# The second layer's projection inside the first layer's attention block, with shared buffers and first loads issued ahead

**Trace summary.** One profiled execution on the slowest core, in us unless ns is written; L12 is line 12 of the kernel. 1 busy time (PEld: TensorE's weight loads), 2 busy tenths in 40 slices (PEclk: granted clock), 3 DMA queues, 4 the chain that ended last, 5 costly groups with the idle time before them and its releaser, 6 DMA issues.

```text
span 2476.6 us, 104924 instructions
## 1 busy us (share of the span) xinstructions
PE 2329.6 (94%) x49481; PEld 2317.2 (94%) x49481; DVE 2211.8 (89%) x2223; ACT 2177.4 (88%) x1663; POOL 39.2 (2%) x25
## 2 busy tenths in 40 slices
PE   4999999999999999479999899999999999999996
PEld 4999999999999999479999899999999999999996
DVE  7999898988889897678999899999999998899997
ACT  6998888888888886289999999998999999999994
POOL 0000000000000000000000000000000000000001
PEclk7999999999999999789999999999999999999998
DMA  6899999999999996275777667675677766676663
GB/s 232 333 375 385 372 389 363 394 367 382 377 370 383 379 377 242 85 231 180 230 227 229 184 220 235 208 232 197 212 218 227 226 210 203 206 232 231 212 223 138
DMA packets 369007, 663.59 MB, mean 268 GB/s; under 512 B 63616, under 2 KB 326592, under 8 KB 349120
## 3 DMA queue, kind: packets, MB, share of 16 engines
q1 hardware_dynamic: 368576, 656.89, 75.1%
HBM read 578.03 MB, written 78.81 MB: 265 GB/s over the span
## 4 chain that ended last, share of the span: by engine, by line
PE 35%; ACT 10%; DVE 6%; issue 5%; DMA 1%; POOL 0%; POOLq 0%; SPq 0%; DVEq 0%
PE l_bank L1165 18%; PE l_bank L1162 9%; ACT l_mask L936 9%; PE l_bank L1155 4%; PE l_bank L1158 4%; DVE l_mask L1008 3%; DVE l_mask L1017 2%; DMA l_edge<-edge_bytes 1%; ACT l_values L947 1%; DVE l_neg L1025 0%; DVE l_rest L998 0%; ACT l_values L942 0%; DVE l_sums L1035 0%; POOL l_rstd L1129 0%; DMA l_s_rows<-score_rows 0%
## 5 line engine op out<-in xcount | busy, mean ns | idle before, releaser
L936 ACT ACTIVATE l_mask<-l_s_rows,l_t_neg 128x2048 int8<-128x2048 f32 x660 | 1260.8, 1991 | 25.8 <-PE l_bank L1165 22.8
L1162 PE MATMUL l_bank<-l_values,l_edge 128*128 128x66 f16 x12288 | 1099.1, 193 | 36.2 <-DVE l_mask L1017 17.1
L1162 PEld LDWEIGHTS l_bank<-l_values,l_edge 128*128 128x128 fp8e4 x12288 | 1084.2, 98 | 38.0 <-DVE l_mask L1017 23.4
L1165 PE MATMUL l_bank<-l_values,l_mask 128*128 128x132 f16 x12288 | 1101.9, 222 | 4.6 <-issue 4.2
L1165 PEld LDWEIGHTS l_bank<-l_values,l_mask 128*128 128x128 fp8e4 x12288 | 1087.8, 97 | 7.9 <-issue 7.6
L732 PE MATMUL l_bank<-l_values,l_mask 128*128 128x129 f16 x8192 | 930.6, 220 | 29.2 <-DVE l_neg L604 28.6
L732 PE MATMUL l_bank<-l_values,l_neg 128*128 128x129 f16 x8192 | 930.4, 220 | 0.0
L1017 DVE SCALAR_TENSOR_TENSOR l_mask<-l_mask,l_edge 128x2048 int32<-128x2048 int32 x256 | 586.1, 2289 | 95.2 <-ACT l_mask L936 36.5
L732 PEld LDWEIGHTS l_bank<-l_values,l_mask 128*128 128x128 fp8e3 (+1 forms) x8192 | 633.0, 98 | 31.9 <-DVE l_neg L604 30.9
L508 ACT ACTIVATE l_mask<-l_s_rows,l_t_neg 128x1024 int8<-128x1024 f32 x512 | 546.0, 1138 | 106.6 <-PE l_bank L732 106.6
L732 PEld LDWEIGHTS l_bank<-l_values,l_neg 128*128 128x128 fp8e3 (+1 forms) x8192 | 633.5, 98 | 0.0
(11 more groups left out here) (82 smaller groups left out, 635.2 us busy)
## 6 DMA issues: line engine op xcount, KB each, us to landing
l_adj_sb<-adj SPq DMA_DIRECT2D x128, 2048.0 KB, 11.1
l_edge<-edge_bytes SPq DMA_DIRECT2D x512, 512.0 KB, 4.8
edge_bytes<-l_next_edge SPq DMA_DIRECT2D x128, 512.0 KB, 5.7
l_s_rows<-score_rows SPq DMA_DIRECT2D x16, 1024.0 KB, 8.2
l_feat_t<-x_t SPq DMA_DIRECT2D x8, 512.0 KB, 6.6
l_s_rows<-score_rows SPq DMA_DIRECT2D x8, 512.0 KB, 11.2
l_x_sb<-x SPq DMA_DIRECT2D x8, 512.0 KB, 10.7
x<-l_x_sb SPq DMA_DIRECT2D x8, 512.0 KB, 12.7
```

The costliest lines, as they stand in the source:

```text
L936: last = nc.scalar.activation(tile_of(mask[g % MASKS], t), row_of(p), ACT.Sign, bias=bias_of(g, t), scale=-1.0)
L1162: nc.tensor.matmul(banks[b][:, below_at:below_at + C], lhs(edges), below, start=begin and within == 0, stop=False, skip_group_check=True)
L1165: last = nc.tensor.matmul(banks[b][:, below_at:above_at + C], lhs(pos), both, start=False, stop=end, skip_group_check=True)
```

**Timings so far.**

| | before |
|---|---|
| median of 3 runs | 2476.76 us (2473.65 to 2477.15) |
| the profiled execution | 2478.34 us, span 2476.6 us |
| mean granted TensorE clock | 0.978 |
| TensorE matmul busy | 2329.6 us, 94% |
| VectorE busy | 2211.8 us, 89% |
| ScalarE busy | 2177.4 us, 88% |
| GpSimd busy | 39.2 us, 2% |
| read and written | 578.03 MB and 78.81 MB |

**Reference program.**

```python
# layer 0: one head
Wh = X @ Ws
e = leaky_relu(Wh @ a[:d] + (Wh @ a[d:]).T, 0.2)
e = where(A > 0, e, -9e15)
x = layernorm(x + softmax(e, axis=1) @ Wh)
# layer 1: four heads of 32
h = (x @ W.T).reshape(n, 4, 32)
e = leaky_relu(e_src[:, None, :] + e_dst[None, :, :], 0.2)
e = where(adj == 0, -inf, e)          # softmax over the neighbours
x = layernorm(x + einsum('ijh,jhd->ihd', softmax(e, axis=1), h))
```

**Modification.** The two layers now share one set of buffers for values, adjacency slots, score rows, identity and projection weights. The first layer's projection block also issues the first three adjacency loads and loads and prepares the second layer's projection weights. The second layer's projection block is gone: each finished slab of the first layer's output but the last is loaded back into a slot during the last blocks, and transposes, projection and scores run at the end of the first layer's attention block, two groups of four tiles in turn (VectorE copies the even group's transposes, ScalarE the odd one's), with the last slab's closing steps between them on VectorE. There the values of four heads are kept by one instruction and their maximum taken by one, where four did it. The first four blocks' edges and the first score rows of layer two are loaded before its block begins. In layer one's opening, ScalarE now finds the first edges ahead of the first compares. In layer two, the lift of a later head's quarter moves from the fifth to the sixth block after the split's beginning. Masks and edges of layer two lie in the shared slots.

```diff
--- before.py
+++ after.py
+class Shared:
+
+
+    def __init__(self, nc, keep, ctx, layers, tiles):
+        sb = lambda s, shape, dt: ctx.enter_context(nc.sbuf_tensor(s, shape, dt))
+        sem = lambda s: keep.enter_context(nc.semaphore(s))
+        first, heads = layers
+        per_layer = lambda L: L.sweeps * L.sweep_heads * tiles
+        self.values = sb("values", [P, tiles * first.row_stride], FP16)
+        self.slots = [sb(f"slots{i}", [P, JB * first.slab], I32) for i in range(ADJS)]
+        self.spare = sb("spare", [P, 2 * (tiles // GROUPS) * first.width], FP32)
+        self.rows = sb("rows", [P, 2 * first.slab], FP32)
+        self.ident = sb("ident", [P, P], FP32)
+        self.proj = sb("proj", [P, P + 2 * heads.heads], FP32)
+        self.all_sum = sb("all_sum", [P, first.width], FP32)
...
+        n = per_layer(heads)
+        heads.place(self.values[:, :], self.spare[:, 0:n], self.spare[:, n:3 * n],
+                    self.spare[:, 3 * n:5 * n], tiles)
+        self.adj_in = [sem(f"adj_in{i}") for i in range(ADJS)]
+        self.edge_in = [sem(f"edge_in{i}") for i in range(EDGES)]
+        self.rows_in = [sem(f"rows_in{i}") for i in range(2)]
 
 
...
+            sp.dma_start(att_sb[:, :], att).then_inc(weights_in, 16)
+            for g in range(0, groups, 2):
+                sp.dma_start(feat_t[:, g * gw:(g + 2) * gw],
+                             x_t[:, g * gw:(g + 2) * gw]).then_inc(feat_in[g // 2], 16)
+            src = adj.rearrange("(p c) r n -> p c r n", c=nb)
+            for g in range(OPENING_ADJS):
+                sp.dma_start(shared.slots[g][:, :], src[0, g, :, :]).then_inc(shared.adj_in[g], 16)
+            sp.dma_start(next_sb[:, 0:P], proj1).then_inc(next_in, 16)
+            sp.dma_start(next_t_sb[:, :], proj1_t).then_inc(next_in, 16)
+            sp.wait_ge(att_zero, 1)
+            d = P // H
+            for k in range(2):
+                for h in range(H):
+                    sp.dma_start(next_att[h * d:(h + 1) * d, k * H + h:k * H + h + 1],
+                                 att1[k][h]).then_inc(next_in, 16)
+            sp.wait_ge(rows_ready, 1)
+            sp.dma_start(score_row_dram.rearrange("h (t p) -> (h t) p", p=P),
+                         row_sb[0:tiles, :]).then_inc(rows_stored, 16)
+            sp.wait_ge(rows_stored, 16)
...
+        feat_t = [floats(neg[0])[:, k * JB * P:(k + 1) * JB * P] for k in range(2)]
+        scores = floats(mask[0])[:, 0:2 * pairs].rearrange("p (c t) -> p c t", c=2 * H)
+        row_sb = floats(mask[0])[:, 2 * pairs:3 * pairs].rearrange("p (r q) -> p r q", q=P)
...
+            def stage(k):
+                sp.wait_ge(y_stored, 16 * (k + 1))
+                sp.dma_start(staged(k), row_tiles(x1, k)).then_inc(slabs_in[k], 16)
+
+            def load_first_edges():
+                strips_of = heads.slab // STRIP
+                edge_src = edge_bytes.rearrange("(s k c) p (t r) -> s c k p t r", k=strips_of, c=nb,
+                                                t=JB)
+                for g in range(EDGES):
+                    to_slot = first_edges(shared, last_slots, heads, g)
+                    to_strip = to_slot.rearrange("p (t k r) -> p k t r", t=JB, r=STRIP)
+                    for strip in range(strips_of):
+                        sp.dma_start(to_strip[:, strip], edge_src[0, g, strip]
+                                     ).then_inc(shared.edge_in[g], 16)
+
             load_rows(0)
-            for g in range(OPENING_ADJS):
-                load_adj(g)
             load_residual(0)
...
+                if g == blocks - 4:
+                    for k in range(4):
+                        stage(k)
+                if g == blocks - 3:
+                    for k in range(4, passes - 2):
+                        stage(k)
+                if g == blocks - 2:
+                    load_residual(passes - 1)
+                    stage(passes - 2)
             for i in range(STORES):
                 sp.wait_ge(edge_stored[i], 16 * len(range(i, blocks, STORES)))
+            load_first_edges()
+            store(passes - 1)
+            sp.wait_ge(rows_ready, 1)
+            row_pairs = next_row_dram.rearrange("h (t p) -> (h t) p", p=P)
+            for r in range(row_blocks):
+                sp.dma_start(row_pairs[r * P:(r + 1) * P, :], row_sb[:, r, :]
+                             ).then_inc(rows_stored, 16)
+            sp.wait_ge(rows_stored, 16 * row_blocks)
+            sp.dma_start(shared.rows[:, :], next_row_dram[0:1, 0:heads.slab]
+                         .partition_broadcast(P).rearrange("p a n -> p (a n)")
+                         ).then_inc(shared.rows_in[0], 16)
+            sp.wait_ge(y_stored, 16 * passes)
 
...
+            find_edges(0)
             high(0)
             compare(0)
             lift(0)
-            find_edges(0)
...
+            def keep_values(g):
+                act.wait_ge(val_done, g + 1)
+                nc.scalar.activation(heads.kept(g * JB, (g + 1) * JB),
+                                     val_ps[g % 2][:, :, 0:P].rearrange("p t (s w) -> p s t w", s=H),
+                                     ACT.Copy).then_inc(val_kept, 1)
+                nc.scalar.activation(
+                    scores[:, :, g * JB:(g + 1) * JB].rearrange("p c t -> p t c"),
+                    val_ps[g % 2][:, :, P:P + 2 * H], ACT.Copy).then_inc(scores_ready, 1)
+
+            for g in range(tiles // JB):
+                if g % 2 == 0:
+                    act.wait_ge(tr_done, g + 2)
+                    nc.scalar.activation(feat_t[1], tr_ps[1], ACT.Copy).then_inc(feat_odd, 1)
+                keep_values(g)
+            act.wait_ge(rows_done, 1)
+            nc.scalar.activation(row_sb[:, :, :],
+                                 row_ps[:, 0:pairs].rearrange("p (r q) -> p r q", q=P),
+                                 ACT.Copy).then_inc(rows_ready, 1)
...
-            for c in range(nb):
-                finish_step(passes - 1, c)
+            groups = tiles // JB
+
+            def copy_feat(g):
+                dve.wait_ge(tr_done, g + 1)
+                nc.vector.tensor_copy(feat_t[0], tr_ps[0]).then_inc(feat_even, 1)
+
+            def largest(g):
+                dve.wait_ge(val_kept, g + 1)
+                nc.vector.tensor_reduce(val_max[:, g:g + 1], heads.kept(g * JB, (g + 1) * JB),
+                                        AX.XYZ, ALU.max, apply_absolute_value=True
+                                        ).then_inc(val_max_ready, 1)
+
+            for g in range(groups):
+                if g % 2 == 0:
+                    copy_feat(g)
+                finish_step(passes - 1, g + 2)
+                largest(g)
...
+            def transpose(g):
+                slab = g * JB // IT
+                if slab < passes - 1:
+                    pe.wait_ge(slabs_in[slab], 16)
+                else:
+                    pe.wait_ge(y_ready, passes)
+                if g < 2:
+                    pe.wait_ge(bank_out, (passes - 1) * IT + g + 1)
+                elif g % 2 == 0:
+                    pe.wait_ge(feat_even, g // 2)
+                else:
+                    pe.wait_ge(feat_odd, g // 2)
+                for t in range(JB):
+                    last = nc.tensor.transpose(tr_ps[g % 2][:, t * P:(t + 1) * P],
+                                               feature_tile(g * JB + t), shared.ident[:, :])
+                last.then_inc(tr_done, 1)
+
+            groups = tiles // JB
+            transpose(0)
+            for g in range(groups):
+                if g + 1 < groups:
+                    transpose(g + 1)
+                if g % 2 == 0:
+                    pe.wait_ge(feat_even, g // 2 + 1)
+                else:
+                    pe.wait_ge(feat_odd, g // 2 + 1)
+                if g < 2:
+                    pe.wait_ge(bank_out, (passes - 1) * IT + 4 + 2 * g)
+                else:
+                    pe.wait_ge(scores_ready, g - 1)
+                for t in range(JB):
+                    last = nc.tensor.matmul(val_ps[g % 2][:, t, 0:P + 2 * H],
+                                            feat_t[g % 2][:, t * P:(t + 1) * P],
+                                            shared.proj[:, :], start=True, stop=True)
+                last.then_inc(val_done, 1)
+            pe.wait_ge(scores_ready, groups)
+            pe.wait_ge(bank_out, passes * IT)
+            s_flat = scores[:, 0:H, :].rearrange("p h t -> p (h t)")
+            for r in range(row_blocks):
+                last = nc.tensor.transpose(row_ps[:, r * P:(r + 1) * P],
+                                           s_flat[:, r * P:(r + 1) * P], shared.ident[:, :])
+            last.then_inc(rows_done, 1)
+
+    return last_slots
+
+
+def first_edges(shared, last_slots, heads, g):
+
+    words = JB * heads.slab // 4
+    half = shared.slots[last_slots[2 + g // 2]][:, g % 2 * words:(g % 2 + 1) * words]
+    return half.bitcast(I8)
+
+
...
-                    lift(s, q)
+                    if s == 0:
+                        lift(s, q)
```

(175 more changed lines are left out.)

179 lines of the change are left out of this document (89 added, 90 removed).

**Effect.** New time over old: 0.984, so faster.

| | before | after |
|---|---|---|
| median | 2476.95 us (2473.65 to 2480.53, 4 runs) | 2437.28 us (2434.79 to 2440.04, 4 runs) |
| the profiled execution | 2478.34 us, span 2476.6 us | 2440.04 us, span 2438.3 us |
| ratio after to before | | 0.984 (0.9821 to 0.9859) |
| mean granted TensorE clock | 0.978 | 0.986 |
| TensorE matmul, VectorE, ScalarE busy | 2329.6, 2211.8, 2177.4 us | 2322.8, 2203.1, 2177.8 us |

A forecast was written before the change was run, and what follows sets the result against it. The prediction took TensorE to bound nearly all of the kernel (2329.6 us busy of 2476.6), with gains only where it idles: 2476.8 - 15 - 4 - 8 - 1 = 2449 us, between 2437 and 2461.

The forecast's parts named there:

- the three places: Where TensorE stands idle: between the layers (-15 us), the start of layer one (-4), ScalarE's waits in splitting passes (-8).
- the lift: Layer two's splitting passes: ScalarE's waits for the remainder, three a pass in three passes, go one block later; -8 us.
- one window of 35 us: Splitting passes: TensorE was busy 31.5 of 35 us there, at a granted clock of 0.95.
- Between the layers: From layer one's last eviction to layer two's first aggregation matmul, 72.5 us before; terms -22, +9 and -2, together -15.
- a wait gone: Between the layers: the wait until the first transpose at 1014.25 goes, slabs staged and weights there; about -22 us.
- a slower projection: Projection loop between the layers: eight pairs at about 5 us, 40 us instead of 31, also carrying closing steps; +9.
- earlier loads: Between the layers: edges already loaded and score rows asked for earlier give -2 us.
- The opening: Start of layer one: adjacency lands early, but the score row queues behind 6 MB and the compares follow it; -4 us.
- Loads in place when layer two opens: Opening of layer two: loads already in place there give -1 us.
- The fear that the later lift would starve TensorE: Splitting passes: TensorE waits for split values a few times each; part of the 2485 us slower case, chance 0.03 for slower.

**Why the prediction was right, and where its sum was off.**

The forecast was 2449 us (2437 to 2461), and the kernel took 2437.28 us. The direction and the three places (between the layers, the opening of layer one, the passes that split a later head's values) were right. The range just held, by 0.3 us, which is luck: nearly all of the 11.7 us missing belong to one term, the lift.

- **The main cause: ScalarE's wait before the lift.** In the passes in which the values of a later head are split, ScalarE came to the lift before VectorE had made the remainder. With that lift alone moved one block later, the old kernel took 2456.24 us instead of 2478.79, 22.6 us less; with it alone put back, the new kernel took 2457.34 us instead of 2437.28, 20.1 us more. It is about half of the 39.7 us. The prediction saw the wait but gave its removal 8 us, without a working. It read the longest wait, 3.2 us, as one of three alike; they are 2.2, 3.2 and 2.2 us, 7.6 a pass. The step that failed is the size of this term: the three passes became 17.6 us shorter in the old kernel and 18.5 in the changed one.
- **Why 8 us was too little.** The prediction held that TensorE bounds nearly all of the kernel, and set beside the wait one window of 35 us, in which TensorE was idle for 3.5. TensorE had more idle time, at the turn to the next pass. Its waits from 1316 to 1424 us before and from 1297 to 1405 us after, that is, in pass 3 and the beginning of pass 4 (engine, line, what it waited for, us in total, times, longest):

```profile
PE l_bank L1162 <- DVE l_sums L1035: 4.6, 2, 2.3
PE l_bank L1155 <- issue: 3.5, 1, 3.5
...
PE l_bank L1330 <- DVE l_sums L1203: 1.6, 1, 1.6
PE l_bank L1323 <- issue: 1.1, 1, 1.1
```

  That is 8.1 us and then 2.7, 5.4 us less for a pass that became 5.7 us shorter. On ScalarE it is seen at once: 85.3 us of work and 7.6 us of waits in a pass of 92.9 us, then 86 us of work and a wait of 0.9 in 87.2. About three quarters of the waits' time came back (5.9 us of 7.6 a pass, by the run with the lift alone); the rest went into that new wait and into other work that now falls in the pass.
- **It was the wait, not the load of the block.** With the lift moved two blocks instead of one, to a place with three compares and the next high part, the passes stayed at 87.2 to 87.3 us.
- **The clock was a companion in these passes.** Before the change the granted clock fell from 1.00 (2.4 GHz) to 0.50 (1.2 GHz) five times in or right behind them, after TensorE had stood idle; after the change no fall is left there. But with the lift put back, one splitting pass at a mean clock of 0.96 and one at 1.00 took 93.1 us each. What the falls cost in the passes behind them was not tested.
- **Between the layers: forecast -15 us, measured -17.1.** The forecast was a wait gone, a slower projection and earlier loads. The wait before the first transpose went (22.6 us to -0.6, forecast -22). The projection, from the first transpose to the score rows' own, went from 32.4 to 40.1 us (forecast +9, measured +7.7), because VectorE took the maximum of an odd group before it copied the next even one. With only that copy put first, the stretch took 29.8 us and the kernel 2422.74 us. From there to the first matmul of layer two it was 17.5 us and became 15.9 (forecast -2).
- **The opening: forecast -4 us, measured -4.4 at the end of layer one.** The reason given was that the score row has to pass behind the 6 MB of adjacency. Its landing took 5.8 us instead of 1.8, and the attention block began 1.8 us later (30.67 to 32.48); the last 0.7 us of that SyncE waited for TensorE, which prepared the second layer's weights from 0.1 KB loads that came in late as well. Yet the first matmul was 6.3 us earlier, since VectorE found its first edges at 34.8 us instead of 40.5. Part of that was lost again by the second block: the adjacency load issued behind it came 4.7 us earlier (61.77 to 57.10). With the old opening in the new kernel the first matmul was at 52.8 us and layer one ended 6.0 us later.
- **Loads in place when layer two opens: forecast -1 us, measured none.** Layer two's first pass took 90.5 us with and without them; its first masking follows ScalarE's first compares, not the edges.
- **The fear that the later lift would starve TensorE did not come true.** Within pass 3 TensorE waited 1.1 us instead of 3.5.

The Trainium skill, "Perfetto Trace Analysis", section "Optimization Strategy", holds that the most-contended engine can change between regimes of one kernel and that gaps are looked for within a regime. This trace agrees in part: ScalarE is busy 88% of the whole span before the change and in 85.95 of 87 us of a splitting pass after it. TensorE is marked busy for 85.89 us of the same window, so busy time does not name one engine there; that ScalarE's waits set the old length is shown by the runs that moved the lift alone.

```profile
1297.00:1384.00 87.00, 85.89 (x2071) 85.77 (x2068) 84.46 (x68) 85.95 (x58) 0.00 (x0) 1.00 0.70 217
```

(The window of pass 3 of the kernel after; the first busy time is TensorE's, the fourth ScalarE's.)

Left open: which engine limits a splitting pass now, what made up the 4 us beyond the loop in the run with the copy first, and how far the other passes' scatter of 1 to 4 us between profiles is the change's doing.

**What to carry to other kernels.**

Price a wait over its whole stage, and over the stage's turn to the next, not in one window. Every engine's work and waits add up to the stage's length, so the sum alone proves nothing. Find the wait behind which the other engines' waits stand (here VectorE's and TensorE's stood behind ScalarE's), and ask how busy each engine would be without it: that bounds the gain (here 7.6 us of waits a pass gave 5.9). An in-order engine that waits for another's product is best given that product one slot later, if nobody needs it sooner. When a loop alternates two buffers, put the copy that feeds the next matmul ahead of the reductions that only close the last one.

**What the runs showed of the hardware.**

- Small transfers issued behind large ones in the same queue landed late: the 32 KB store of the score row landed after 1.8 us without the adjacency loads ahead of it and after 5.8 us with them. The loads of 0.1 KB issued right behind those 6 MB took 20.8 us; with the old opening, behind the 4 MB of features alone, they took 7.6. Rows of the transfer view of 5 to 35 us, kernel after (KB each, median us to landing):

```profile
slots<-adj SPq DMA_DIRECT2D x3, 2048.0 KB, 18.1
...
project_next_att<-att_src SPq DMA_DIRECT2D x4, 0.1 KB, 20.8
...
score_rows<-project_row_sb SPq DMA_DIRECT2D x1, 32.0 KB, 5.8
```

  The same two of the changed kernel with the old opening:

```profile
project_next_att<-att_src SPq DMA_DIRECT2D x4, 0.1 KB, 7.6
...
score_rows<-project_row_sb SPq DMA_DIRECT2D x1, 32.0 KB, 1.8
```

- A fall of the clock cost a little less than half of its length. In two windows of the kernel before, TensorE had the same mix of 66 and 132 column matmuls, at 1.00 and at 0.50, and no wait:

```profile
1300.00:1304.00 4.00, 4.00 (x95) 4.00 (x93) 3.29 (x3) 4.00 (x3) 0.00 (x0) 1.00 0.94 282
...
1423.00:1426.40 3.40, 3.40 (x46) 3.40 (x44) 3.40 (x4) 2.50 (x2) 0.00 (x0) 0.50 0.02 5
```

  The counts in these rows include matmuls that were under way at the window's edges, so the pace is taken from starts in the timeline. Eight pairs took 0.70 us at 1.00, seven pairs 1.16 us at 0.50:

```profile
1300.85 0.19 PE L1162 MATMUL l_bank<-l_values,l_edge 128*128 128x66 f16 x1
...
1301.55 0.19 PE L1162 MATMUL l_bank<-l_values,l_edge 128*128 128x66 f16 x1
...
1423.42 0.26 PE L1162 MATMUL l_bank<-l_values,l_edge 128*128 128x66 f16 x1
...
1424.58 0.26 PE L1162 MATMUL l_bank<-l_values,l_edge 128*128 128x66 f16 x1
```

  So a pair took 0.088 us at full clock and 0.166 at the lower level, and the 3.4 us there lost 1.6 us (3.4 - 3.4 x 0.088 / 0.166). The Trainium skill, "TensorE: Matmul & The Clock Gate", section "Terms", puts the penalty at about the throttled time times the share of pulses withheld, which would be an estimate of 1.7 us for 3.4 us; the trace shows a little less.
